# Graph stage a sample at a time, with the two VectorE chains interleaved and two small steps moved to VectorE

## The chip, the cores and the metric

One core of one Trainium2 chip runs the whole program. The metric is the device time of one execution in microseconds (us). Engines in the profile: PE is TensorE (PEld its weight loads), DVE VectorE, ACT ScalarE, POOL GpSimd, SP SyncE, which only issues transfers here. Lines (L1235) are those of the kernel before.

## The reference, cut to what matters

x has 8 samples of 1024 rows of 256 float32. Four residual layers follow each other: graph attention, a mixture of eight expert feed-forward layers, a graph convolution, a state-space (scan) layer. The change touches only the third, with what it takes from the second and gives to the fourth:

```python
x = x + _L0_ffn_ref(_layernorm(x), ...)       # two experts' results per row, weighted
# graph convolution:
deg_inv_sqrt = jnp.where(deg > 0, jax.lax.rsqrt(deg), 0.0)
norm_adj = adj * deg_inv_sqrt[:, None] * deg_inv_sqrt[None, :]
support = jnp.einsum('bni,io->bno', layernorm(x), weight)
x = x + jnp.einsum('nm,bmo->bno', norm_adj, support) + bias
x = x + _L1_ffn_ref(_layernorm(x), ...)       # needs layernorm(x), kept transposed
```

## The kernel before

The stages run one after another: attention, routing, experts, then `graph_phase` (L1051), then the scan stage. A stage starts when the one before is done on every engine.

`graph_phase` works on tiles of 128 rows by 256 columns, 64 in all, 8 to a sample. Before the change it takes samples in pairs: four blocks of `TP` = 16 tiles. Every engine runs the same list of turns; in turn u each step handles the tile that `LAG` says (`item`, `turns`), so a step with lag 7 in turn 20 handles tile 13. `blocks` writes the turns out for blocks 0 and 1 and the last ones, and puts those between into a `Fori` loop, which runs once. Each engine executes its steps in the order of its tuple in `turns(...)`, and waits at semaphores.

For each tile:

- **gather** (GpSimd, lag 0, L1190): two indirect transfers bring the two experts' rows into `gat` (4 buffers).
- **sum** (lag 3): VectorE forms `ta` = x1 + w0 * gat0 (L1292) and `x2` = ta + w1 * gat1 (L1296), then `statistics`: moments (bn_stats, L1272), mean and variance (bn_aggr, L1275). An empty instruction (`sem_inc(s_tick)`) stands between the last two. GpSimd then runs `scale`: variance + epsilon (`ve`, L1177), power -0.5 (`rstd`, L1179), and after it adds the bias: `x2b` = x2 + bias (L1199).
- **norm** (VectorE, lag 4, L1282): `xn` = (x2 - mean) * rstd.
- **turn** (lag 5): TensorE transposes `xn` (L1214) into `ps_tp`, ScalarE copies it to `xnT` (L1258).
- **support** (lag 6): TensorE multiplies with the weight (L1221); **keep** (lag 7): ScalarE scales and copies to `sup` (L1253). SyncE issues the next load of x1 at the last tile of a block (L1149).
- **product** (lag 24): TensorE multiplies the transposed adjacency with `sup` (L1235). Both samples of the pair stand side by side, so a matmul has 512 columns. One output tile pair takes two turns: four matmuls in each.
- **x3** (lag 26): VectorE adds the product to `x2b` (L1308) and runs `statistics` on it; GpSimd runs `scale`.
- **norm4**, **turn4** (lags 27, 28): normalise (L1282), transpose (L1214), copy to `xT4` (L1263). SyncE stores `x3` (L1155, once for a pair, 256 KB) and the transposed tile (L1157, 128 KB). In its queue each store waits behind those before it.

The steps of one engine, in the order of a turn, are for VectorE: norm, sum, norm4, x3; for GpSimd: gather, scale of x3, scale of sum and bias; for TensorE: product, turn, support, turn4; for SyncE: keep (the load), turn4 (the stores); for ScalarE: keep, turn, turn4.

Of the kernel before, what the change touches and what calls it, by code (L numbers as in the profile page):

```python
# [7 lines left out]
I32 = mybir.dt.int32  # L8
# [4 lines left out]
P = 128  # L13
# [1037 lines left out]
def graph_phase(nc, life, keep, dinv, x1_d, y_d, adjT, weight, bias, x3_d, xn4T_d):  # L1051
# [9 lines left out]
    NP2 = T // N // 2  # L1061
    TP = 2 * NT
    EPS = 1e-5
    LAG = dict(sum=3, norm=4, turn=5, support=6, keep=7, product=24, x3=26, norm4=27, turn4=28)
    with ExitStack() as ctx:
# [5 lines left out]
        neghalf = m.sb("neghalf", [P, 1])  # L1071
        x1s = m.sb("x1", [P, 2, TP, C])
        gi = m.sb("gi", [P, 2, 2, TP], I32)
        wt = m.sb("wt", [P, 2, 2, TP])
# [3 lines left out]
        x2b = m.sb("x2b", [P, 2, TP, C])  # L1078
# [8 lines left out]
        mv = [m.sb(f"mv{k}", [P, 2, 2]) for k in range(2)]  # L1087
        ve = [m.sb(f"ve{k}", [P, 2]) for k in range(2)]
# [11 lines left out]
        x1_v = x1_d.rearrange("(b q t p) c -> b p (q t) c", p=P, q=2, t=NT)  # L1100
        x3_v = x3_d.rearrange("(b q t p) c -> b t p q c", p=P, q=2, t=NT)
        xT_v = xn4T_d.rearrange("k p (b i n) -> b i p k n", n=P, i=TP)


        def blocks(eng, body):

            body(0, 0)
            body(1, 1)
# [3 lines left out]
            body(NP2, 0)  # L1112
            body(NP2 + 1, 1)

        def item(p, slot, u, step):

            back, i = divmod(LAG.get(step, 0) - u + TP - 1, TP)
            i = TP - 1 - i
            if isinstance(p, int) and not 0 <= p - back < NP2:
                return None  # L1120
            return p - back if back else p, (slot - back) % 2, i

        def turns(eng, steps):

            def body(p, slot):
                for u in range(TP):
# [4 lines left out]
            blocks(eng, body)  # L1131

        @block.sync
        def _(sp):
# [10 lines left out]
            def load(p, q, i):  # L1145

                if i == TP - 1 and not (isinstance(p, int) and p + 2 >= NP2):
                    sp.wait_ge(s_x2, p * TP + TP)
                    sp.dma_start(x1s[:, q], x1_v[bass.ds(p + 2, 1)].rearrange("o p t c -> p (o t) c")).then_inc(s_x[q], 16)  # L1149

            def store(p, q, i):
                n, r = i // 2, i % 2
                if r == 0:
                    sp.wait_ge(s_x3, p * TP + i + 2)
                    sp.dma_start(x3_v[bass.ds(p, 1), n].rearrange("o p q c -> p (o q) c"), x3[:, n % 2]).then_inc(s_st[n % 2], 16)  # L1155
                sp.wait_ge(s_xT[1], p * TP + i + 3)
                sp.dma_start(xT_v[bass.ds(p, 1), r * NT + n].rearrange("o p k n -> p (o k) n"),  # L1157
                             xT4[:, i % 4, :].rearrange("p (k n) -> p k n", k=KC)).then_inc(s_s[i % 4], 16)
            turns(sp, (("keep", load), ("turn4", store)))
            for q in range(2):  # L1160
                sp.wait_ge(s_st[q], 16 + 16 * NP2 * NT // 2)
            for q in range(4):
                sp.wait_ge(s_s[q], 16 + 16 * NP2 * TP // 4)

        @block.gpsimd
        def _(pool):
            pool.sem_inc(s_x2b, 2)
# [4 lines left out]
            def scale(k, p, i):  # L1172

                s = i % 2
                pool.wait_ge(s_mv[k], p * TP + i + 1)
                pool.sem_inc(s_pt, 1)
                nc.gpsimd.tensor_scalar(ve[k][:, s:s + 1], mv[k][:, s, 1:2], EPS, None, ALU.add).then_inc(s_ve[k], 1)  # L1177
                pool.wait_ge(s_ve[k], p * TP + i + 1)
                nc.gpsimd.tensor_tensor(rstd[k][:, s:s + 1], ve[k][:, s:s + 1], neghalf[:, :], ALU.pow).then_inc(s_rstd[k], 1)  # L1179

            def gather(p, q, i):
                if i == 0:
                    nc.gpsimd.tensor_copy(gi[:, q], gidx[:, :, bass.ds(p * TP, TP)]).then_inc(s_gi, 1)
                    pool.wait_ge(s_gi, p + 1)
                    pool.sem_inc(s_pt, 1)
                if not (isinstance(p, int) and p * TP + i < 4):
                    pool.wait_ge(s_x2, p * TP + i - 3)
# [5 lines left out]
            def after_sum(p, q, i):  # L1193
                scale(0, p, i)
                if i == 0 and isinstance(p, int) and p == 0:
                    pool.wait_ge(s_c, 32)
                if not (isinstance(p, int) and p < 2):
                    pool.wait_ge(s_x3, (p - 2) * TP + 2 * (i % NT) + i // NT + 1)
                nc.gpsimd.tensor_tensor(x2b[:, q, i, :], x2[:, i % 2, :], bias_bc[:, :], ALU.add).then_inc(s_x2b, 1)  # L1199

            turns(pool, (("gather", gather), ("x3", lambda p, q, i: scale(1, p, i)), ("sum", after_sum)))

        @block.tensor
        def _(pe):
# [5 lines left out]
            def turn(k, src, dst, p, i):  # L1210
                pe.wait_ge(s_xn[k], p * TP + i + 1)
                pe.wait_ge(s_xT[k], p * TP + i + 1)
# [4 lines left out]
            def support(p, q, i):  # L1217
                pe.wait_ge(s_xT[0], p * TP + i + 3)
                pe.wait_ge(s_sup, p * TP + i + 1)
# [5 lines left out]
            def product(p, q, i):  # L1225

                n, half = i // 2, i % 2
                if i == 0:
                    pe.wait_ge(s_sup, p * TP + TP + 2)
                    if isinstance(p, int) and p == 0:  # L1230
                        pe.wait_ge(s_aT, 16)
                if half == 0 and not (isinstance(p, int) and p * NT + n < 2):
                    pe.wait_ge(s_x3, p * TP + 2 * n - 2)
                for mt in range(half * NT // 2, (half + 1) * NT // 2):
                    last = nc.tensor.matmul(ps_o[:, n % 2, :], aT[:, mt, n * P:n * P + P],  # L1235
                                            sup[:, q, mt, :, :].rearrange("p q c -> p (q c)"), start=(mt == 0), stop=(mt == NT - 1))
                if half == 1:
                    last.then_inc(s_po, 1)
# [5 lines left out]
        def _(act):  # L1244
# [4 lines left out]
            def keep_support(p, q, i):  # L1249
                act.wait_ge(s_sp, p * TP + i + 1)  # L1250
                if i == 0 and not (isinstance(p, int) and p < 2):
                    act.wait_ge(s_po, (p - 1) * NT)
                nc.scalar.activation(sup[:, q, i % NT, i // NT, :], ps_s[:, i % 2, 0:C], ACT.Copy,  # L1253
                                     scale=dinv[:, i % NT:i % NT + 1]).then_inc(s_sup, 1)

            def copy_turned(p, q, i):
                act.wait_ge(s_tp[0], p * TP + i + 3)
                nc.scalar.activation(xnT[:, i % 2, :], ps_tp[:, i % 2, 0:C], ACT.Copy).then_inc(s_xT[0], 1)  # L1258

            def copy_turned4(p, q, i):  # L1260
                act.wait_ge(s_tp[1], p * TP + i + 3)
                act.wait_ge(s_s[i % 4], p * (16 * TP // 4) + 16 * (i // 4 + 1))
# [1026 lines left out]
```

## Time and profile before

| | us |
|---|---|
| median of 3 runs | 5547.47 |
| lowest, highest | 5508.63, 5554.25 |
| profiled execution | 5545.39 |
| its span on the core | 5543.4 |

Busy shares of the span: TensorE 86%, VectorE 71%, ScalarE 69%, GpSimd 65%; mean granted TensorE clock 0.930. They are means over stages with different limits, most of all of the long scan stage. The graph stage is the part from about 1350 to 1802 us. In the timeline each row is one instruction, or several alike, with its start, its length, and in brackets how long the engine had been idle and what ended that. A row's start to the next row's start is a better price than its length.

### The profile page before, as it was taken

To read this page: it belongs to the slowest core of one execution; us is meant where nothing else is said; L and a number is where in the kernel's file an instruction comes from. 1 tells how busy PE (TensorE), PEld (TensorE's weight loads), DVE (VectorE), ACT (ScalarE), POOL (GpSimd) and SP (SyncE) were. 2 spreads that over 40 slices of the span, in tenths; PEclk is the share of its full clock that TensorE was granted. 3 is DMA by queue.
4 is the path that set the end of the run, shared out by engine and by line. 5 is a ranking of instruction groups with operands and counts; after the bars stand their busy time and mean duration, and the time that the engine had idled before them with its cause. 6 is when DMAs were issued, how large, how long until landed. Compare 5 with 4: busy or idle time off the path is not lost. (4 is left out here: it accounts for less than half of the span.)

```text
span 5543.4 us, 99071 instructions
## 1 busy us (share of the span) xinstructions
PE 4761.5 (86%) x27620; PEld 3681.2 (66%) x27620; DVE 3920.1 (71%) x5075; ACT 3819.6 (69%) x7601; POOL 3602.0 (65%) x3203
## 2 busy tenths in 40 slices
PE   7888689997788688898888898888889899888887
PEld 5777477776344367677666776766767667676676
DVE  7777621111554588887887978888788788888887
ACT  5555032221111689898898889889889889988896
POOL 1111021101873478798888888888889889888898
PEclk9999769998799799899999999999999999999999
DMA  1111232212332223223232222232322223222232
GB/s 68 48 48 56 95 43 66 61 52 94 86 102 74 59 72 92 83 85 88 77 92 84 79 91 83 87 90 80 91 76 90 87 81 94 80 87 89 75 94 75
DMA packets 284362, 437.08 MB, mean 79 GB/s; under 512 B 35837, under 2 KB 129917, under 8 KB 283165
## 3 DMA queue, kind: packets, MB, share of 16 engines
q1 hardware_dynamic: 273821, 403.43, 23.4%
q0 software_dynamic: 9984, 27.28, 2.8%
q8 instruction: 221, 3.62, 0.3%
q14 instruction: 336, 2.75, 0.2%
HBM read 377.12 MB, written 53.48 MB: 78 GB/s over the span
## 5 line engine op out<-in xcount | busy, mean ns | idle before, releaser
L1861 POOL TENSOR_TENSOR mb_hC<-mb_h,mb_C 128x512 f32<-128x512 f32 x2048 | 2623.3, 1311 | 513.8 <-PE mb_ps_y L1608 480.7
L1990 ACT ACTIVATE mb_dA<-mb_delta,mb_A 128x512 f32<-128x512 f32 x1664 | 1176.5, 715 | 124.4 <-DVE mb_h L2153 121.4
L1608 PE MATMUL mb_ps_y<-mb_ident,mb_hC 128*128 128x128 f32 x8192 | 1240.4, 279 | 16.3 <-POOL mb_hC L1861 15.7
L1958 ACT ACTIVATE mb_X<-mb_duT,mb_Bt 128x256 f32<-128x256 f32 x2496 | 1161.8, 499 | 0.1
L1589 PE MATMUL mb_ps_d<-mb_ident,mb_X 128*128 128x128 f32 x4992 | 878.9, 287 | 317.7 <-DVE mb_h L2153 268.5
L1589 PEld LDWEIGHTS mb_ps_d<-mb_ident,mb_X 128*128 128x128 f32 x4992 | 615.8, 146 | 747.5 <-DVE mb_h L2153 462.1
L2153 DVE TENSOR_TENSOR_SCAN mb_h<-mb_dA,mb_hl,mb_ps_d 128x512 f32<-128x512 f32 x832 | 1022.0, 1263 | 97.8 <-PE mb_ps_d L1591 64.0
L2153 DVE TENSOR_TENSOR_SCAN mb_h<-mb_dA,mb_ps_d 128x512 f32<-128x512 f32 x832 | 973.1, 1203 | 113.5 <-PE mb_ps_d L1591 89.6
L1608 PEld LDWEIGHTS mb_ps_y<-mb_ident,mb_hC 128*128 128x128 f32 x8192 | 991.4, 145 | 58.5 <-POOL mb_hC L1861 26.0
L1591 PE MATMUL mb_ps_d<-mb_diagB,mb_duT 128*128 128x128 f32 x3328 | 667.3, 283 | 0.0
L1591 PEld LDWEIGHTS mb_ps_d<-mb_diagB,mb_duT 128*128 128x128 f32 x3328 | 526.9, 200 | 0.0
L1853 POOL TENSOR_TENSOR mb_dBu<-mb_du,mb_B 128x512 f32<-128x512 f32 x384 | 492.5, 1290 | 39.4 <-DVE mb_du L2126 35.4
L1016 ACT ACTIVATE ex_hT<-ex_ps,ex_b1c 128x307 f32<-128x307 f32 x256 | 132.5, 517 | 406.4 <-PE ex_ps L976 406.4
L1572 PE MATMUL mb_ps_a<-mb_xT,fused_wf 128*128 128x512 f32 x632 | 341.6, 624 | 51.4 <-DVE mb_u L2092 38.0
L951 POOL DMA_INDIRECT ex_xg<-xn_dram,tab_table x80 | 76.1, 951 | 475.8 <-PE ex_ps_tp L966 264.4
L2153 DVE TENSOR_TENSOR_SCAN mb_h<-mb_ps_d,mb_hl,mb_dBu 128x512 f32<-128x512 f32 x192 | 240.3, 1267 | 84.1 <-POOL mb_dBu L1853 41.8
L222 POOL TENSOR_SCALAR att_ve<-att_mv 128x1 f32<-128x1 f32 x64 | 37.8, 591 | 389.4 <-DVE att_mv L470 389.4
L1654 PE MATMUL mb_ps_b<-fused_wc,mb_z 128*128 128x256 f32 x1024 | 285.7, 385 | 1.6 <-DVE mb_o L2136 0.9
L1993 ACT ACTIVATE mb_ps_d<-mb_delta,mb_A 128x512 f32<-128x512 f32 x384 | 262.8, 684 | 30.2 <-DVE mb_h L2153 28.8
L2153 DVE TENSOR_TENSOR_SCAN mb_h<-mb_ps_d,mb_dBu 128x512 f32<-128x512 f32 x192 | 229.0, 1207 | 72.5 <-ACT mb_ps_d L1993 47.5
L1235 PE MATMUL gr_ps_o<-gr_sup,gr_aT 128*128 128x512 f32 x512 | 250.6, 635 | 34.4 <-DVE gr_x L1308 34.4
L986 PE MATMUL ex_ps<-ew_w,ex_hT 128*128 128x256 f32 (+1 forms) x1280 | 278.2, 380 | 0.6 <-ACT ex_hT L1016 0.6
(252 smaller groups left out, 7282.4 us busy)
## 6 DMA issues: line engine op xcount, KB each, us to landing
mb_C<-mb_BC_dram SPq DMA_DIRECT2D x1024, 256.0 KB, 3.2
ew_w<-in_L_ffn_w_dram SPq DMA_DIRECT2D x16, 1024.0 KB, 7.6
mb_B<-mb_BC_dram SPq DMA_DIRECT2D x48, 256.0 KB, 3.6
y_dram<-ex_o SPq DMA_DIRECT2D x72, 128.0 KB, 1.7
att_x<-in_x_dram SPq DMA_DIRECT2D x8, 1024.0 KB, 5.7
x_dram<-att_x SPq DMA_DIRECT2D x64, 128.0 KB, 1.7
xn_dram<-att_xn SPq DMA_DIRECT2D x64, 128.0 KB, 1.8
gr_x<-x_dram SPq DMA_DIRECT2D x4, 2048.0 KB, 13.5
```

The costliest lines, as they stand in the source:

```text
L986: last = nc.tensor.matmul(ps2[0:n, r % 2, 0:C], hT[:, j, r * P:r * P + n], w2s[:, q, j, :], start=(j == 0), stop=(j == KH - 1))
L1572: return T_.matmul(bank[:, :], wf[:, k, n * P:n * P + P], xT[:, slot, k, :], start=(k == 0), stop=(k == KC - 1))
L1589: T_.transpose(ps_d[:, m % RB, q * P:q * P + P], X[:, (g * 2 * NZ + z_state(p, s)) % RX, q, i * P:i * P + P], ident[:, :])
L1591: last = T_.matmul(ps_d[:, m % RB, q * P:q * P + P], duT[:, turned(g, p), q, i * P:i * P + P], diagB[:, hf, q - NA, ZS.index(s), :], start ...
L1608: last = T_.matmul(ps_y[:, i, q * P:q * P + P], hC[:, m % RC, q * P:q * P + P], ident[:, :], is_transpose=True, start=False, stop=(s == NS ...
L1654: last = T_.matmul(ps_b[:, t * C:t * C + C], z[:, k, (2 * s + t) * P:(2 * s + t) * P + P], wc[:, k, :], start=(k == 0), stop=(k == KD - 1))
L1853: G(dBu[:, n % RP, :], du[:, p * NT + i, :], Bb[:, PS.index(s), :], ALU.mult).then_inc(s_bu, 1)
L1861: G(hC[:, m % RC, :], h[:, m % RH, :], Cb[:, s % NC, :], ALU.mult).then_inc(s_hc, 1)
L1958: S(X[:, (g * 2 * NZ + n) % RX, q, :], duT[:, turned(g, p), q, :], ACT.Copy, scale=Bt[:, hf, q, s:s + 1]).then_inc(s_xa, 1)
L1990: S(dA[:, m % RA, :], delta[:, g * NI + t, :], ACT.Exp, scale=A[:, g * NI + t, s:s + 1]).then_inc(s_da, 1)
L1993: S(ps_d[:, m % RB, :], delta[:, g * NI + t, :], ACT.Exp, scale=A[:, g * NI + t, s:s + 1]).then_inc(s_da, 1)
L2153: V.tensor_tensor_scan(out=h[:, m % RH, :], data0=dA[:, m % RA, :] if s in ZS else ps_d[:, m % RB, :], data1=ps_d[:, m % RB, :] if s in ZS ...
```

## The change

- The stage takes one sample at a time: blocks of 8 tiles, `NB` = 8 blocks. A product makes one tile of 256 columns with eight matmuls in one turn. `LAG`: product 24 to 16, x3 26 to 17, norm4 27 to 18, turn4 28 to 19. The x1 load is 1 MB for each sample; x3 is stored per tile (128 KB).
- The turns are all written out; the loop is gone.
- Epsilon (L1177) and bias (L1199) are done on VectorE; GpSimd's `scale` is the power alone.
- VectorE's two chains (of a tile after `x2`, of a tile after `x3`) are laced: their instructions alternate, each with one wait of its own, and the empty instruction is gone.

```diff
-    LAG = dict(sum=3, norm=4, turn=5, support=6, keep=7, product=24, x3=26, norm4=27, turn4=28)
+    LAG = dict(sum=3, norm=4, turn=5, support=6, keep=7, product=16, x3=17, norm4=18, turn4=19)
...
-        x1s = m.sb("x1", [P, 2, TP, C])
+        x1s = m.sb("x1", [P, 2, NT, C])
...
-        sup = m.sb("sup", [P, 2, NT, 2, C])
-        x3 = m.sb("x3", [P, 2, 2, C])
+        sup = m.sb("sup", [P, 2, NT, C])
+        x3 = m.sb("x3", [P, 2, C])
...
-            with eng.Fori(0, NP2 // 2 - 1) as k:
-                body(k * 2 + 2, 0)
-                body(k * 2 + 3, 1)
...
+            for p in range(NB + 3):
+                body(p, p % 2)
...
             def store(p, q, i):
...
+                sp.wait_ge(s_x3, p * NT + i + 1)
+                sp.dma_start(x3_v[bass.ds(p, 1), i].rearrange("o p c -> p (o c)"), x3[:, i % 2, :]).then_inc(s_st[i % 2], 16)
+                sp.wait_ge(s_xT[1], p * NT + i + 3)
+                sp.dma_start(xT_v[bass.ds(p, 1), i].rearrange("o p k n -> p (o k) n"),
...
             def scale(k, p, i):
...
-                nc.gpsimd.tensor_scalar(ve[k][:, s:s + 1], mv[k][:, s, 1:2], EPS, None, ALU.add).then_inc(s_ve[k], 1)
...
-                nc.gpsimd.tensor_tensor(x2b[:, q, i, :], x2[:, i % 2, :], bias_bc[:, :], ALU.add).then_inc(s_x2b, 1)
...
             def product(p, q, i):
...
+                if not (isinstance(p, int) and p * NT + i < 2):
+                    pe.wait_ge(s_x3, p * NT + i - 1)
+                for mt in range(NT):
+                    last = nc.tensor.matmul(ps_o[:, i % 2, 0:C], aT[:, mt, i * P:i * P + P], sup[:, q, mt, :],
+                                            start=(mt == 0), stop=(mt == NT - 1))
+                last.then_inc(s_po, 1)
...
             def add_graph(p, q, i):
...
+                dve.wait_ge(s_po, p * NT + i + 1)
+                dve.wait_ge(s_st[i % 2], p * (8 * NT) + 16 * (i // 2 + 1))
+                dve.wait_ge(s_x2b, p * NT + i + 1)
...
-            turns(dve, (("norm", lambda p, q, i: normalise(0, x2[:, i % 2, :], xn[:, i % 2, :], p, i)), ("sum", add_experts),
-                        ("norm4", lambda p, q, i: normalise(1, x3[:, i // 2 % 2, i % 2, :], xn4[:, i % 2, :], p, i)),
-                        ("x3", add_graph)))
...
+            turns(dve, (("norm", lambda p, q, i: normalise(0, x2[:, i % 2, :], xn[:, i % 2, :], p, i)),
+                        ("norm4", lambda p, q, i: normalise(1, x3[:, i % 2, :], xn4[:, i % 2, :], p, i)),
+                        ("x3", add_graph), ("sum", first_expert), of(1, moments), ("sum", second_expert), of(1, mean),
+                        of(0, moments), of(1, variance), ("sum", add_bias), of(0, mean), of(0, variance)))
```

`of(k, step)` runs a step for the tile of `sum` (k = 0) or of `x3` (k = 1). `moments`, `mean` and `variance` are bn_stats, bn_aggr and the epsilon add.

## Rows read from the trace of the kernel before

**Rows 1.** stretch with all steps: busy us of PE, PEld, DVE, ACT, POOL; clock, DMA, GB/s
```profile
1469.00:1705.00 236.00, 202.96 (x614) 106.90 (x613) 139.69 (x350) 42.79 (x113) 172.90 (x272) 0.93 0.36 93
```

**Rows 2.** timeline, one full turn: start, length, engine, line, operation, [idle before <-releaser]
```profile
1564.00 0.74 DVE L1282 TENSOR_SCALAR gr_xn<-gr_x,gr_mv,gr_rstd 128x256 f32<-128x256 f32 x1 [2.04 <-POOL gr_rstd L1179]
...
1564.66 0.47 DVE L1292 SCALAR_TENSOR_TENSOR gr_ta<-gr_gat,gr_wt,gr_x 128x256 f32<-128x256 f32 x1
...
1565.68 0.43 DVE L1272 BATCH_NORM_STATS2 gr_st<-gr_x 128x6 f32<-128x256 f32 x1
...
1566.40 0.41 DVE L1282 TENSOR_SCALAR gr_xn<-gr_x,gr_mv,gr_rstd 128x256 f32<-128x256 f32 x1
...
1566.73 0.47 DVE L1308 SCALAR_TENSOR_TENSOR gr_x<-gr_ps_o,keep_dinv,gr_x2b 128x256 f32<-128x256 f32 x1
...
1567.82 0.18 DVE L1275 BATCH_NORM_AGGREGATE gr_mv<-gr_st 128x2 f32<-128x6 f32 x1 [0.15 <-DVE gr_st L1272]
...
1568.20 0.23 POOL L1177 TENSOR_SCALAR gr_ve<-gr_mv 128x1 f32<-128x1 f32 x1 [0.86 <-DVE gr_mv L1275]
...
1569.37 0.57 POOL L1179 TENSOR_TENSOR gr_rstd<-gr_ve,gr_neghalf 128x1 f32<-128x1 f32 x1
...
1570.04 0.74 DVE L1282 TENSOR_SCALAR gr_xn<-gr_x,gr_mv,gr_rstd 128x256 f32<-128x256 f32 x1 [2.04 <-POOL gr_rstd L1179]
```

**Rows 3.** timeline, GpSimd in one early turn, before products start
```profile
1392.04 1.33 POOL L1190 DMA_INDIRECT gr_gat<-y_dram,gr_gi  x1 [0.17 <-issue]
...
1394.64 0.26 POOL L1177 TENSOR_SCALAR gr_ve<-gr_mv 128x1 f32<-128x1 f32 x1
...
1396.42 1.33 POOL L1190 DMA_INDIRECT gr_gat<-y_dram,gr_gi  x1 [0.17 <-issue]
```

**Rows 4.** timeline, TensorE in several stretches, and the issue of a transposed store
```profile
1099.80 33.83 PE L986 MATMUL ex_ps<-ew_w,ex_hT 128*128 128x256 f32 x156
...
1451.79 5.50 PE L1235 MATMUL gr_ps_o<-gr_sup,gr_aT 128*128 128x512 f32 x8
...
1715.41 1.03 PE L1221 MATMUL gr_ps_s<-gr_w,gr_xnT 128*128 128x256 f32 x4
1716.28 0.38 PE L1214 MATMUL gr_ps_t<-gr_ident,gr_xn 128*128 128x128 f32 x2
...
1726.37 0.38 PE L1214 MATMUL gr_ps_t<-gr_ident,gr_xn 128*128 128x128 f32 x2
1726.59 3.60 PE L1235 MATMUL gr_ps_o<-gr_sup,gr_aT 128*128 128x512 f32 x8
1730.02 0.38 PE L1214 MATMUL gr_ps_t<-gr_ident,gr_xn 128*128 128x128 f32 x2
...
1730.85 4.03 SPq L1157 DMA_DIRECT2D xn4T_dram<-gr_xT  x2
...
1792.14 0.60 PE L1214 MATMUL gr_ps_t<-gr_ident,gr_xn 128*128 128x128 f32 x4
```

**Rows 5.** timeline, first load, first use, and first load of the scan stage
```profile
1350.76 0.47 SPq L1141 DMA_DIRECT2D gr_x<-x_dram  x1
...
1366.09 0.18 DVE L1289 COPY gr_wt<-keep_wk 128x32 f32<-128x32 f32 x1 [19.45 <-DMA gr_x<-x_dram]
...
1802.21 0.38 SPq L1482 DMA_DIRECT2D mb_xp<-in_L_ffn_W_xprojT_dram  x1
```

**Rows 6.** groups of VectorE by line and shape: count, busy us, mean ns, idle before
```profile
L1037 DVE TENSOR_TENSOR ex_o<-ex_ps,ew_b 128x256 f32<-128x256 f32 x72 | 30.6, 425 | 253.2 <-PE ex_ps L986 253.2
...
L441 DVE TENSOR_SCALAR att_nmx<-att_mx 128x1 f32<-128x1 f32 x64 | 9.8, 154 | 2.2
```

**Rows 7.** the page's DMA issues: count, KB each, median us from issue to landing
```profile
att_x<-in_x_dram SPq DMA_DIRECT2D x8, 1024.0 KB, 5.7
x_dram<-att_x SPq DMA_DIRECT2D x64, 128.0 KB, 1.7
...
x_dram<-gr_x SPq DMA_DIRECT2D x32, 256.0 KB, 3.3
```

More of the change, by code:

```diff
@@ L1125, in body @@
             def body(p, slot):
-                for u in range(TP):
+                for u in range(NT):
                     for name, step in steps:
@@ L1130, in body @@
                             step(*what)
-            blocks(eng, body)
+            blocks(body)
         @block.sync
@@ L1191, in gather @@
                                             in_offset=bass.IndirectOffsetOnAxis(ap=gi[:, q, k, i:i + 1], axis=0)).then_inc(s_g[i % 4], 16)
[L1193 to L1198, printed above, removed]
-                nc.gpsimd.tensor_tensor(x2b[:, q, i, :], x2[:, i % 2, :], bias_bc[:, :], ALU.add).then_inc(s_x2b, 1)
-            turns(pool, (("gather", gather), ("x3", lambda p, q, i: scale(1, p, i)), ("sum", after_sum)))
+            turns(pool, (("gather", gather), ("x3", lambda p, q, i: scale(1, p, i)), ("sum", lambda p, q, i: scale(0, p, i))))
         @block.tensor
@@ L1225, in product @@
             def product(p, q, i):
-                n, half = i // 2, i % 2
                 if i == 0:
-                    pe.wait_ge(s_sup, p * TP + TP + 2)
+                    pe.wait_ge(s_sup, p * NT + NT + 2)
                     if isinstance(p, int) and p == 0:
                         pe.wait_ge(s_aT, 16)
[L1232 to L1238, printed above, removed]
+                if not (isinstance(p, int) and p * NT + i < 2):
[4 more added lines that the diff above has]
+                last.then_inc(s_po, 1)
             turns(pe, (("product", product), ("turn", lambda p, q, i: turn(0, xn, ps_tp, p, i)), ("support", support),
@@ new lines, in mean, with variance, of @@
+            def mean(k, p, i):
+                dve.wait_ge(s_bn[k], p * NT + i + 1)
+                V.bn_aggr(mv[k][:, i % 2, :], st[k][:, i % 2, :]).then_inc(s_mv[k], 1)
+            def variance(k, p, i):
+                dve.wait_ge(s_mv[k], p * NT + i + 1)
+                V.tensor_scalar(ve[k][:, i % 2:i % 2 + 1], mv[k][:, i % 2, 1:2], EPS, None, ALU.add).then_inc(s_ve[k], 1)
+            def of(k, step):
+                return (("sum", "x3")[k], lambda p, q, i: step(k, p, i))
+            turns(dve, (("norm", lambda p, q, i: normalise(0, x2[:, i % 2, :], xn[:, i % 2, :], p, i)),
+                        ("norm4", lambda p, q, i: normalise(1, x3[:, i % 2, :], xn4[:, i % 2, :], p, i)),
+                        ("x3", add_graph), ("sum", first_expert), of(1, moments), ("sum", second_expert), of(1, mean),
+                        of(0, moments), of(1, variance), ("sum", add_bias), of(0, mean), of(0, variance)))
```

116 lines of the change are left out of this document (48 added, 68 removed).

## The prediction

> **What bounds the kernel now.** I read the page first: one core, span 5543.4 us, and behind the graph stage a long scan stage whose input has the same layout in both kernels. So only the graph stage can change the time. It runs from its first load (1350.76) to the first load of the scan stage (1802.21) [rows 5]: 451 us. In the stretch in which all its steps run [rows 1], TensorE is 86% busy, but at granted clock 0.93, and VectorE 59%. Neither is full, so a chain of waits sets the pace. The timeline of one turn [rows 2] shows it. Normalise to normalise is 6.04 us (1564.00 to 1570.04). VectorE works until its second variance (L1275, 1567.82 + 0.18 = 1568.00), then sits idle 2.04 us, while GpSimd does epsilon, power, epsilon, power; the last power ends at 1569.94, and VectorE starts 0.10 later. Two chains of small steps stand end to end: 4.0 us of VectorE plus 2.04 of GpSimd. The 39 turns of [rows 1] take 236 us, 6.05 each. This stretch holds the loop and turns outside it, so the loop itself costs nothing that taking it away could give back.
>
> Before products start, a turn is 4.38 us (gather to gather, 1392.04 to 1396.42) and GpSimd is never idle but for issue [rows 3]. At the end, without gathers, TensorE sets the pace at 3.65 us: product 3.43, second turning 0.22 [rows 4].
>
> **How many turns.** Before, the last product of 64 half products is in turn 87 (lag 24), now in turn 79 (lag 16). The turns removed all come from the cheap start: the first product moves from turn 24 to turn 16. Turns are numbered by the tile gathered in them; adding begins in turn 3 in both.
>
> **The start.** x1 of a sample is 1 MB instead of 2 MB. Before, 15.3 us pass from issue to the first use (1350.76 to 1366.09) [rows 5]. Bounds: 5.7 us, the 1 MB load of the attention stage [rows 7], and 15.3 (the gathers decide). I take 9.3, since half the bytes must go and gathers share the engines: first sum at 1360.1.
>
> **Turns 3 to 14.** GpSimd loses epsilon and bias. From gather to epsilon stays 2.60 us; epsilon, power, bias and gap, 1.78 us (1394.64 to 1396.42), become the power alone, 0.57, and the gap, 0.17 [rows 2, 3]. New turn 3.34 us. VectorE's chain here is normalise 0.33, first expert 0.51, second 0.51, moments 0.35, bias 0.34, mean 0.21, variance 0.15, signal, power and signal 0.87 = 3.27 (worked out below), just under it; with nothing overlapped it is 3.9. Twelve turns at 3.34 = 40.1: turn 15, and with it about the first product (TensorE runs almost a turn ahead), at 1400.2. Before: 1451.79 [rows 4].
>
> **A full turn on VectorE.** Its price rests on how instructions follow each other [rows 2]. Where the next needs nothing fresh, it starts 0.08 before the end (0.41 long, next after 0.33). Where it needs the one just before, it starts 0.03 after (two multiply-adds in 1.02 us, 0.48 each). Mean after moments waits 0.15, with the empty instruction that the change drops. Lacing turns nearly all pairs into the first kind. Two operations are new: VectorE's epsilon, 128x1, 0.154 us by the nearest row, and the bias add, 0.425 by a 128x256 add that reads PSUM [rows 6]. Lower bounds for them: hidden wholly; upper: their full length plus 0.03. In order: normalise 0.33, normalise4 0.33, x3 0.39, first expert 0.39, moments 0.35, second expert 0.40, mean 0.14, moments 0.35, epsilon 0.10, bias 0.34, mean 0.21 (its epsilon depends on it), epsilon 0.15, signal to GpSimd 0.20 (1568.00 to 1568.20), power 0.57, signal back 0.10: **4.35 us**. With no overlap at all and 0.03 after each of twelve instructions it is 5.43. Of these, 0.87 is idle where 2.04 was.
>
> The 0.74 of normalise in [rows 2] against 0.41 of normalise4: the first runs while GpSimd adds the bias. That add leaves GpSimd, so I count 0.41; if another GpSimd instruction meets it, up to 0.33 is back, and the loop is 5.76 at most. The Trainium skill (SBUF — State Buffer, Who interferes with whom) says that VectorE and GpSimd share a port pair as an exclusive lock, taken also by a VectorE instruction with two SBUF inputs against a GpSimd read. By it the moved bias add holds back the power of the other chain, which is issued just then, some 0.2 us; the sum would be 4.5 instead of 4.35, still below TensorE's turn.
>
> **A full turn on GpSimd.** Two gathers 2.60, two powers 1.14, gap 0.17: 3.9 us, under both others.
>
> **A full turn on TensorE.** A product is now 8 matmuls of 256 columns instead of 4 of 512: the profile books each as two records, so 16 instead of 8, with 16 weight loads. The nearest row is the experts' stream of 128x256: 156 in 33.83 us, 0.217 each [rows 4], so 3.45 against 3.43. First turning 0.22 (two records, like the second), support 0.87 (1715.41 to 1716.28), second turning 0.22: **4.75 us**. That is above 4.35, so TensorE becomes the bound. Never waiting long, it should be granted full clock; before, it fell in turns after a wait (0.93) [rows 1]. The first product found it at the lower level: 5.50 us instead of 3.60 [rows 4]; I count 6.4 us for that whole turn.
>
> **Waits that move.** x3 (lag 17) reads the product of the turn before, and product t waits for x3 of t-2: one turn of slack, no cost. Two others matter.
> First, x3(t+2) needs buffer t%2 back: store t has landed. SyncE issues it behind the transposed store of t-1, which waits for the copy of TensorE's last step of the turn just before. From that step's start to that issue is 0.83 us (1730.02 to 1730.85) [rows 4], so 0.61 from TensorE's turn end; an issue more, 0.5; landing 1.7 us for 128 KB, 3.3 for 256 KB [rows 7]: x3 starts 2.8 to 4.4 us after TensorE's turn end. TensorE wants it, 0.5 long, one turn later: up to 4.2 is free. I take 3.1, no cost. Queued behind the waiting x3 is all of VectorE's turn, 4.35 us to the next x3.
> Second, SyncE issues the next 1 MB load ahead of a store. Six loads are in turns 14, 22, ... 54; five fall among stores. The store then lands with or after the load: 1.6 + 5.7 = 7.3 us at worst, 3.1 over the limit; at best none. I take 2.3 each: 11.5 us.
> ScalarE's first support copy of a sample waits for a product of its own turn, which frees the buffer; behind it stand copies that follow that product on TensorE anyway. Cost nothing; uncovered, one product, 3.4 us, six times.
>
> **The sum.** 1400.2 + 6.4 (turn 16) + 53 x 4.75 (turns 17 to 69, with turning and support) 251.8 + 10 x 3.67 (products without them) 36.7 + loads 11.5 = 1706.6. After the last product came x3, normalise, turning, copy, store: 1792.14 to 1802.21, 10.1 us [rows 4, 5]; now one tile less waits, but the store wait is new: 10.1 again. Stage end 1716.7 instead of 1802.2, gain 85.5. The profiled execution took 5545.4 us (2 more than its span), so 5460. It lies 2 us below the median 5547.5.
>
> **Rivals.**
> *VectorE with GpSimd stays the bound* (full turn above 4.75). For: the loop's signals and the lengths of new instructions are borrowed; twelve waits of their own, and normalise may meet a gather. Against: 0.4 us of slack. Midway between 4.75 and 5.76, 5.2 us: 53 x 0.45 = 24 more, 4 more at the start, less 8 of the load stalls, which such a loop hides: 5480.
> *The store wait is the bound.* Two turns hold x3 0.5, TensorE's turn 4.75 and the delay d: turn = (5.25 + d)/2. Under the load of gathers d could be 6.3: 5.8 us, 56 more, less the 11.5 counted: 5504. Against: 1.7 us for 128 KB.
> *The change does not do what it says*: laced instructions still each wait 0.15 and the GpSimd hop stays long, turn 6.05: 53 x 1.3 = 69 more, less 11.5: 5517, all gain from the shorter start. Against: 2.04 us of GpSimd steps are down to one power.
> *Slower: TensorE pays by the matmul, not by the column.* If a 256-column record took the 0.43 us of a 512-column one (3.43 / 8), each product is 3.44 longer: 63 x 3.44 = 217, less stalls: 5665. It overturns the gain once a record takes above 0.30 us (85.5 / (63 x 16) = 0.085 over 0.217). Against: the experts' row. The Trainium skill (TensorE: Matmul & The Clock Gate, Back-to-back issue gap) says that weight loads and matmuls together set the spacing; by that rule doubled loads could cost something.
>
> **How the numbers follow.** TensorE-bound as forecast 0.57, VectorE loop 0.25, store wait 0.10, nothing from the lacing 0.05, per-matmul price 0.03. Range: down to 5425, that is no load stall and the early load (15 less), and part of the spread of the runs, one of which was 39 below the median; up to 5500, the unlaced loop of 5.43 (36 more). This leaves out most of the last three cases. Faster by over 1% (below 5492; 1% is about what a measurement of this kernel can tell from no change): 0.57, most of 0.25, a part of 0.10: 0.83. Within 1%: 0.14. Slower: 0.03.
>
> **What would show it.** First sum near 1360; gathers 3.3 us apart before products; products' starts 4.75 apart, records 0.217 apart, clock near 1.0; VectorE idle before x3 (on a store) rather than before normalise; TensorE stalls of 2 to 3 us once in eight turns; scan stage starting near 1717. Wrong, if normalise still waits for the power with TensorE idle, or if x3 waits every turn for a store while TensorE idles.

## The result and the profile after

| | before | after |
|---|---|---|
| median of 4 runs, us | 5538.20 | 5473.84 |
| lowest, highest | 5508.63, 5554.25 | 5447.89, 5481.89 |
| ratio, 95% interval | | 0.9890 (0.9852 to 0.9928) |
| profiled execution (span) | 5545.39 (5543.4) | 5481.89 (5480.0) |
| graph stage in it | 451.4 | 410.2 |
| from there to the end of the span's work (scan stage) | 3741.2 | 3718.4 |

The changed kernel is about 1.1% faster (0.7% when it was measured again, below). I forecast 5460, between 5425 and 5500, but the graph stage gained 41 us where I had forecast 85.5. The 22.8 us of the scan stage, whose code is the same, I do not put down to the change: over thirteen profiles of this study that stage took 3696.5 to 3741.7 us, whatever the graph stage was. So from here on the graph stage is what is compared, in four parts: from the first x1 load to the first sum, to the first record of the first product, to the last record of the last product, and to the scan stage's first load.

Line numbers are now those of the changed kernel: L1262 first expert, L1268 second, L1275 bias, L1281 x3, L1286 moments, L1290 mean, L1294 epsilon, L1253 normalise, L1167 power, L1214 product, L1194 turning, L1201 support, L1143 load of x1, L1147 store of x3, L1149 transposed store.

Windows view of the changed kernel, the stretch with products and gathers (columns as in [rows 1]):

```profile
1409.00:1700.00 291.00, 259.44 (x1215) 220.71 (x1214) 176.10 (x613) 56.18 (x149) 156.76 (x204) 0.94 0.41 106
```

TensorE is 89% busy, but at clock 0.94; "never waiting long" did not come about. The waits view of the same stretch (engine, line, what it waited for: total us, times, longest):

```profile
DVE gr_x L1281 <- issue: 49.9, 14, 7.6
DVE gr_xn L1253 <- POOL gr_rstd L1167: 37.6, 52, 1.7
DVE gr_x L1281 <- DMA x_dram<-gr_x: 15.3, 4, 4.9
...
PE gr_ps_o L1214 <- DVE gr_x L1281: 31.6, 16, 6.1
```

VectorE waits twice: 0.7 us a turn for the power, which is what is left of that wait with the chains laced, and 65 us in 18 places before x3. TensorE waits for just that x3, 31.6 us in 16 places. The timeline shows both, and the start (start, length, engine, line, operation, [idle before <-releaser]):

```profile
1351.40 0.43 SPq L1135 DMA_DIRECT2D gr_x<-x_dram  x1
1351.87 0.58 SPq L1136 DMA_DIRECT2D gr_aT<-in_adjT_dram  x1
1352.50 2.87 SPq L1137 DMA_DIRECT2D gr_x<-x_dram  x1
...
1360.59 0.53 DVE L1262 SCALAR_TENSOR_TENSOR gr_ta<-gr_gat,gr_wt,gr_x 128x256 f32<-128x256 f32 x1 [1.22 <-DMA gr_gat<-y_dram,gr_gi]
...
1367.62 0.99 POOL L1178 DMA_INDIRECT gr_gat<-y_dram,gr_gi  x1 [0.18 <-issue]
...
1370.81 1.13 POOL L1178 DMA_INDIRECT gr_gat<-y_dram,gr_gi  x1 [0.19 <-issue]
...
1386.37 0.48 DVE L1262 SCALAR_TENSOR_TENSOR gr_ta<-gr_gat,gr_wt,gr_x 128x256 f32<-128x256 f32 x1 [0.70 <-DMA gr_gat<-y_dram,gr_gi]
...
1396.58 0.18 DVE L1259 COPY gr_wt<-keep_wk 128x16 f32<-128x16 f32 x1 [6.99 <-DMA gr_x<-x_dram]
1396.79 0.48 DVE L1262 SCALAR_TENSOR_TENSOR gr_ta<-gr_gat,gr_wt,gr_x 128x256 f32<-128x256 f32 x1
...
1408.46 5.20 PE L1214 MATMUL gr_ps_o<-gr_sup,gr_aT 128*128 128x256 f32 x16
...
1414.58 0.59 PE L1214 MATMUL gr_ps_o<-gr_sup,gr_aT 128*128 128x256 f32 x2
...
1486.69 0.48 DVE L1281 SCALAR_TENSOR_TENSOR gr_x<-gr_ps_o,keep_dinv,gr_x2b 128x256 f32<-128x256 f32 x1 [0.81 <-PE gr_ps_o L1214]
...
1487.49 3.62 PE L1214 MATMUL gr_ps_o<-gr_sup,gr_aT 128*128 128x256 f32 x16
...
1488.52 0.47 SPq L1143 DMA_DIRECT2D gr_x<-x_dram  x1
...
1489.04 0.73 SPq L1147 DMA_DIRECT2D x_dram<-gr_x  x1
...
1496.99 0.48 DVE L1281 SCALAR_TENSOR_TENSOR gr_x<-gr_ps_o,keep_dinv,gr_x2b 128x256 f32<-128x256 f32 x1 [6.08 <-issue]
...
1497.53 5.12 PE L1214 MATMUL gr_ps_o<-gr_sup,gr_aT 128*128 128x256 f32 x16 [5.11 <-DVE gr_x L1281]
...
1500.42 0.79 DVE L1253 TENSOR_SCALAR gr_xn<-gr_x,gr_mv,gr_rstd 128x256 f32<-128x256 f32 x2 [0.70 <-POOL gr_rstd L1167]
...
1501.13 0.47 DVE L1281 SCALAR_TENSOR_TENSOR gr_x<-gr_ps_o,keep_dinv,gr_x2b 128x256 f32<-128x256 f32 x1
...
1503.79 2.54 PE L1214 MATMUL gr_ps_o<-gr_sup,gr_aT 128*128 128x256 f32 x11
...
1761.63 0.38 SPq L1468 DMA_DIRECT2D mb_xp<-in_L_ffn_W_xprojT_dram  x1
```

Read it in four places.

- **Start** [rows 5]: first sum 9.2 us after the first load's issue (1351.40 to 1360.59).
- **Early turn** [rows 3]: gather to gather 3.19 us (1367.62 to 1370.81) where nothing is late. Four of the first seven turns took 3.9 to 4.3 us from sum to sum, since the sum waited for its gather, as at 1386.37. And between tile 7 (1386.37) and tile 8 (1396.79) lie 10.4 us, not 3.2: tile 8 is the second sample's first, and its x1 was issued behind the 4 MB adjacency.
- **VectorE** [rows 2]: x3 to x3 without a wait for a store is 4.14 us (1496.99 to 1501.13), 0.70 of it idle for the power, where before it was 6.04 with 2.04.
- **TensorE** [rows 4]: 16 records in 3.62 us, but product starts at 1487.49, 1497.53, 1503.79: 16.30 for two turns. In between, the load went out at 1488.52 and the x3 store behind it at 1489.04. The x3 that needs this store's buffer starts at 1496.99, 7.95 after the store's issue. TensorE is idle 5.11 us, and the product after it takes 5.12 instead of 3.62.

Windows view of the changed kernel over that wait and the first 2.5 us after it:

```profile
1492.40:1497.50 5.10, 0.02 (x1) 0.00 (x0) 0.51 (x2) 0.38 (x1) 0.12 (x1) 0.95 0.71 232
1497.50:1500.00 2.50, 2.47 (x6) 2.02 (x7) 2.18 (x9) 0.00 (x0) 0.81 (x2) 0.50 0.01 3
```

While TensorE waits, the DMA engines are 71% busy and move 232 GB/s; when x3 goes on, they are done. And the product starts at clock 0.50, the 1.2 GHz level.

DMA view of the changed kernel, whole stage (out<-in, queue, operation, count, KB each, median us from issue to landing) [rows 7]:

```profile
x_dram<-gr_x SPq DMA_DIRECT2D x64, 128.0 KB, 2.7
...
gr_x<-x_dram SPq DMA_DIRECT2D x7, 1024.0 KB, 8.0
```

The store takes 2.7 us in the median, where I had taken 1.7; the load 8.0, where I had 5.7. The same view for the one store issued at 1489.04 (1488.9 to 1489.3):

```profile
x_dram<-gr_x SPq DMA_DIRECT2D x1, 128.0 KB, 7.9
```

It lands at 1496.9, and x3 starts at 1496.99: x3 waits for this store, which lands 0.4 us behind the load. The five stores issued right behind a load land after 7.0 to 8.9 us.

Groups by line of the changed kernel, 1409 to 1700 (count, busy us, mean ns) [rows 6]:

```profile
L1275 DVE TENSOR_TENSOR gr_x2b<-gr_x,gr_bias 128x256 f32<-128x256 f32 x51 | 21.2, 415 | 0.0
...
L1294 DVE TENSOR_SCALAR gr_ve<-gr_mv 128x1 f32<-128x1 f32 x100 | 14.5, 145 | 1.7
```

Timeline of a bias add and the power beside it, then the group of the powers of the last turns (1704 to 1760), where no bias is added:

```profile
1561.17 0.42 DVE L1275 TENSOR_TENSOR gr_x2b<-gr_x,gr_bias 128x256 f32<-128x256 f32 x1
...
1561.34 0.68 POOL L1167 TENSOR_TENSOR gr_rstd<-gr_ve,gr_neghalf 128x1 f32<-128x1 f32 x1 [0.51 <-DVE gr_ve L1294]
```

```profile
L1167 POOL TENSOR_TENSOR gr_rstd<-gr_ve,gr_neghalf 128x1 f32<-128x1 f32 x14 | 7.7, 548 | 47.7 <-DVE gr_ve L1294 47.7
```

The bias add takes 0.415 us (0.425 taken), the epsilon 0.145 (0.154 taken). Between 1409 and 1700 the 49 powers that run beside an add take 0.67 us in the mean, the 51 others 0.54. The Trainium skill (SBUF — State Buffer, Who interferes with whom) has the add hold a power back; the trace agrees, with about 0.12 us a turn, not the 0.2 that I worked out from it.

### The profile page after: what moved, and what is told of

Its sections match the earlier page's. It is cut to its first block and busy times, and to the rows that moved or that the text cites. A ratio compares the mean times of both kernels' runs of the same rounds, so it can differ in the third digit from the quotient of the medians.

```text
span 5480.0 us, 99852 instructions
## 1 busy us (share of the span) xinstructions
PE 4749.5 (87%) x28132; PEld 3779.1 (69%) x28132; DVE 3895.5 (71%) x5271; ACT 3816.2 (70%) x7601; POOL 3515.0 (64%) x3015
## 5 line engine op out<-in xcount | busy, mean ns | idle before, releaser
L1214 PE MATMUL gr_ps_o<-gr_sup,gr_aT 128*128 128x256 f32 x1024 | 247.8, 398 | 32.2 <-DVE gr_x L1281 32.2
```

## The experiments

My theory after the result: the missing 44 us are waits of x3 for its buffer, above all when the x3 store runs beside a 1 MB load, plus tile 8's late x1. Rivals: the order in SyncE's queue; 256-column products that are dear in themselves; VectorE's loop.

All stages side by side, in us (parts as said above; each from one profile, the figures good to about 0.1):

| kernel | to first sum | to first product | products | tail | stage | profiled execution |
|---|---|---|---|---|---|---|
| forecast | 9.3 | 40.1 | 306.4 | 10.1 | 365.9 | 5460 |
| before | 15.5 | 85.5 | 339.9 | 10.5 | 451.4 | 5545.4 |
| after | 9.2 | 47.9 | 343.6 | 9.5 | 410.2 | 5481.9 |
| after, again (e12) | 9.2 | 43.6 | 330.5 | 9.6 | 392.9 | 5459.7 |
| four x3 buffers (e1) | 9.2 | 47.5 | 294.1 | 6.8 | 357.6 | 5428.3 |
| load on ScalarE's queue (e2) | 9.8 | 43.9 | 337.1 | 9.6 | 400.4 | 5476.3 |
| second x1 load first (e3) | 8.8 | 44.6 | 339.2 | 9.5 | 402.1 | 5491.0 |
| e1 + e3 (e4) | 9.0 | 42.7 | 293.2 | 6.8 | 351.7 | 5446.9 |
| pairs, laced (e5) | 15.0 | 66.9 | 284.9 | 9.6 | 376.4 | 5428.2 |
| one sample, not laced (e8) | 10.5 | 50.3 | 385.3 | 9.9 | 456.0 | 5505.2 |
| e1, chains one after the other (e6) | 9.9 | 47.5 | 326.1 | 6.8 | 390.3 | 5479.8 |
| load cut in tiles (e9) | 9.0 | 46.3 | 315.8 | 9.2 | 380.2 | 5469.4 |
| e4, one turn earlier (e10) | 8.9 | 39.7 | 295.1 | 6.8 | 350.5 | 5400.8 |
| x3 store a step sooner (e11) | 9.6 | 46.9 | 305.1 | 6.8 | 368.4 | 5433.1 |

### Four buffers for x3

```diff
-        x3 = m.sb("x3", [P, 2, C])
+        x3 = m.sb("x3", [P, 4, C])
...
-                dve.wait_ge(s_st[i % 2], p * (8 * NT) + 16 * (i // 2 + 1))
+                dve.wait_ge(s_st[i % 4], p * (4 * NT) + 16 * (i // 4 + 1))
```

> The changed kernel with four x3 buffers instead of two, so that x3 of tile t waits for the store of t-4, not t-2. The graph stage (its first load to the first load of the scan stage) was 451.4 us before and is 410.2 after. Theory A (x3 waits for a store that stands behind a 1 MB load, and TensorE waits for x3): the five stalls of 6.8 to 9.3 us, 37.5 in all, go; x3 starts stay 4.76 apart through the loads; stage about 370. Rival B (the load slows TensorE's clock or the gathers, and the store wait only shows beside it): five stalls stay, on gathers, stage above 400. The wait for the second x1 load early in the stage (7.3 us) stays in both.

The windows view and the timeline of x3 in this kernel:

```profile
1409.00:1650.00 241.00, 241.00 (x1211) 209.82 (x1210) 177.42 (x617) 56.05 (x148) 156.49 (x205) 1.00 0.50 128
```

```profile
1479.82 0.48 DVE L1281 SCALAR_TENSOR_TENSOR gr_x<-gr_ps_o,keep_dinv,gr_x2b 128x256 f32<-128x256 f32 x1
...
1484.71 0.48 DVE L1281 SCALAR_TENSOR_TENSOR gr_x<-gr_ps_o,keep_dinv,gr_x2b 128x256 f32<-128x256 f32 x1
...
1489.34 0.48 DVE L1281 SCALAR_TENSOR_TENSOR gr_x<-gr_ps_o,keep_dinv,gr_x2b 128x256 f32<-128x256 f32 x1
...
1494.09 0.48 DVE L1281 SCALAR_TENSOR_TENSOR gr_x<-gr_ps_o,keep_dinv,gr_x2b 128x256 f32<-128x256 f32 x1
```

TensorE is busy all 241 us at clock 1.00; x3 to x3 is 4.76 us (three turns in 14.27). With the same loads in flight, more buffers alone take 49.5 us from the products' part (343.6 to 294.1) and 2.7 from the tail. The stores beside a load are as late as they were: in this trace they land after 8.2 to 9.0 us. Only x3 no longer waits for them. So the wait for the store's buffer was the whole loss in this part, and products of 256 columns are not dear: without loads' stalls my terms give 306.4 - 11.5 = 294.9. The stage is 12 us shorter than the 370 that I expected, since the waits without a load went as well.

### The load on another queue, in another order, or in pieces

The load of x1 issued by ScalarE:

```diff
-            turns(sp, (("keep", load), ("turn4", store)))
+            turns(sp, (("turn4", store),))
...
-            turns(act, (("keep", keep_support),
+            turns(act, (("keep", load), ("keep", keep_support),
```

> The changed kernel with the 1 MB loads of x1 for samples 2 to 7 issued by ScalarE instead of SyncE; stores stay on SyncE, two x3 buffers. Theory Q (the store is late because it is behind the load in one queue): the store of that turn lands in about 2.7 us as the others do, stalls go, stage about 373. Rival D (the load keeps the shared DMA engines busy whatever queue it came from): the store still lands 6 to 8 us after issue and the five stalls stay nearly whole, stage above 400. In between: the queues take turns, the store lands in 4 to 5 us, stage 380 to 395.

Timeline of this kernel at such a load, then its DMA view for the store shown (1485.3 to 1485.7):

```profile
1484.72 0.37 ACTq L1247 DMA_DIRECT2D gr_x<-x_dram  x1
...
1485.54 0.47 SPq L1147 DMA_DIRECT2D x_dram<-gr_x  x1
...
1492.40 0.48 DVE L1287 SCALAR_TENSOR_TENSOR gr_x<-gr_ps_o,keep_dinv,gr_x2b 128x256 f32<-128x256 f32 x1 [4.32 <-issue]
```

```profile
x_dram<-gr_x SPq DMA_DIRECT2D x1, 128.0 KB, 6.8
```

The store no longer stands behind the load in its queue, yet it lands after 6.8 us, and x3 starts 6.86 us after its issue; the five such stores land after 6.8 to 9.2 us. 400.4 lies between the two profiles of the unchanged queue (392.9 and 410.2). So the load's place in SyncE's queue isn't the cause. What the two queues still share is the DMA engines, 94% busy from 1486.00 to 1492.30 in this trace and 15% in the 2.7 us behind. How they hold the store, by their bandwidth or by the order in which they finish transfers, no run here shows.

The load of one sample as eight of 128 KB, one in each turn:

```diff
-                if i == NT - 1 and not (isinstance(p, int) and p + 2 >= NB):
-                    sp.wait_ge(s_x2, p * NT + NT)
-                    sp.dma_start(x1s[:, q], ...
+                if p + 2 < NB:
+                    sp.wait_ge(s_x2, p * NT + i + 1)
+                    sp.dma_start(x1s[:, q, i], x1_v[p + 2, :, i]).then_inc(s_x[q], 16)
```

> The changed kernel (two x3 buffers) with each 1 MB load of x1 cut into eight loads of 128 KB, one a turn, ahead of that turn's store. The load on ScalarE's queue left the stalls in place, so the store was late because the DMA engines were busy with the load, from whatever queue. Theory: cut up, the load never holds them for long, the store lands in 3 to 4 us, the five stalls of 7 us go; if a store still passes the free 4.2 us after TensorE's turn end, a few tenths come back each turn. Stage 370 to 385. Rival (total traffic, not its bunching, delays the store): every turn a little longer, stage near 410.

Products' part 315.8 instead of 343.6 and 330.5. The same bytes, spread, cost much less. No x3 store lands later than 5.1 us after its issue now, but x3 still waits for its buffer in 23 places, 42.2 us in all (1409 to 1700), and 21.7 us over the four buffers remain.

The x3 store issued in the turn of its normalise, ahead of the previous tile's transposed store:

```diff
-    LAG = dict(... norm4=18, turn4=19)
+    LAG = dict(... norm4=18, turn4=19, store3=18)
...
-            turns(sp, (("keep", load), ("turn4", store)))
+            turns(sp, (("keep", load), ("store3", store3), ("turn4", store)))
```

> The changed kernel with two x3 buffers, but SyncE issues the store of x3 tile t a turn sooner, before it waits for the transposed tile t-1 (it waits for t-2). Theory (half of the delay of 9.5 us behind a load, and of the 4 us of others, is SyncE's place in the order): the store goes out about 4 us sooner, other waits of x3 vanish, a load stalls TensorE 1 to 2 us instead of 7; stage 365 to 375 with no further buffer. Rival (landing under load is all of it): stage above 395.

Waits view, 1409 to 1660:

```profile
DVE gr_x L1283 <- DMA x_dram<-gr_x: 25.8, 6, 5.8
...
PE gr_ps_o L1216 <- DVE gr_x L1283: 7.9, 6, 2.2
```

18 waits of 65 us became six of 25.8, and of these only 7.9 reach TensorE. The stage is 368.4. In the products' part a store that is issued about a turn sooner gives 38.5 us (25.4 against the changed kernel's second profile), where two more buffers give 49.5 (36.4): some three quarters. SyncE's order does count, then: not the load ahead of the store, but the store's own wait behind the transposed store.

### The second x1 load ahead of the adjacency

```diff
-            sp.dma_start(aT[:, :, :], adjT.rearrange("(t p) n -> p t n", p=P)).then_inc(s_aT, 16)
             sp.dma_start(x1s[:, 1], x1_v[1]).then_inc(s_x[1], 16)
+            sp.dma_start(aT[:, :, :], adjT.rearrange("(t p) n -> p t n", p=P)).then_inc(s_aT, 16)
```

> The changed kernel with the load of the second sample's x1 issued before the 4 MB adjacency instead of after it. Theory (the first expert of tile 8 waits for that load, which stands behind the adjacency): the 10.4 us between the first-expert instructions of tiles 7 and 8 become 3.2, the first product starts 7 us earlier, stage 403. Rival (the adjacency then lands too late for the first product, turn 16, or the gathers are what is late): first product starts as late as it does now, stage 410.

```profile
1388.18 0.48 DVE L1262 SCALAR_TENSOR_TENSOR gr_ta<-gr_gat,gr_wt,gr_x 128x256 f32<-128x256 f32 x1 [1.00 <-DMA gr_gat<-y_dram,gr_gi]
...
1392.17 0.48 DVE L1262 SCALAR_TENSOR_TENSOR gr_ta<-gr_gat,gr_wt,gr_x 128x256 f32<-128x256 f32 x1 [0.75 <-DMA gr_gat<-y_dram,gr_gi]
```

In the timeline of this kernel tile 7 to tile 8 is 3.99 us instead of 10.42, so the wait for x1 is gone. But the first nine turns now take 3.2 to 5.4 us, as sums wait for gathers, and the part is 44.6, against 47.9 and 43.6 without the edit. Alone it gives nothing that can be told from two executions of the same code, and that the stage is the 403 that I expected is luck: only 3.3 of the 8 us come from the start. With four buffers the part is 4.8 shorter (47.5 to 42.7), about as much as two profiles of the changed kernel differ by (4.3).

> Four x3 buffers and the second x1 load first. If the two effects are separate and both lie on the path: stage 410 - 37.5 - 7.3 = 365, near the 366 of the prediction, and 45 us less than the changed kernel in the time too: about 0.981 of the kernel before. If the freed turns only expose another wait (gathers, VectorE, the clock): stage 380 or more, ratio 0.985 or more.

Both together: 5433.15 us median against 5539.61, ratio 0.9799 (0.9761 to 0.9836). The interval lies wholly under that of the change as it stands. The stage is 351.7 where I had expected 365, again because the short waits went too.

### Each part of the change alone

The kernel before with VectorE's laced chains, bias and epsilon on VectorE, but samples still in pairs:

```diff
-            turns(dve, (("norm", lambda p, q, i: normalise(0, ...)), ("sum", add_experts),
-                        ("norm4", lambda p, q, i: normalise(1, x3[:, i // 2 % 2, i % 2, :], ...)),
-                        ("x3", add_graph)))
+            turns(dve, (("norm", lambda p, q, i: normalise(0, ...)),
+                        ("norm4", lambda p, q, i: normalise(1, x3[:, i // 2 % 2, i % 2, :], ...)),
+                        ("x3", add_graph), ("sum", first_expert), of(1, moments), ("sum", second_expert), of(1, mean),
+                        of(0, moments), of(1, variance), ("sum", add_bias), of(0, mean), of(0, variance)))
```

> The kernel before (pairs of samples, loop, lags 24 and 26, x3 stored per pair) with only the VectorE part of the change: epsilon and bias on VectorE, the two chains laced, GpSimd left with the power. Theory A (the store wait is a price of taking one sample at a time, since two x3 buffers then cover two tiles where they covered four): no long stall at the loads. 15.5 us to the first sum, 21 turns of 3.2 to the first product, 46 turns of 4.75, 18 of 3.65, tail 10: stage about 380, which is less than the changed kernel's 410 though it has nine more turns. Rival B (the gain is in taking a sample at a time, VectorE's part gives little): stage above 420.

Its windows view and its waits, 1435 to 1690:

```profile
1435.00:1690.00 255.00, 253.38 (x824) 136.56 (x823) 169.55 (x580) 53.98 (x142) 137.94 (x182) 1.00 0.42 105
```

```profile
DVE gr_xn L1263 <- PE gr_ps_t L1202: 42.7, 43, 3.1
...
DVE gr_x L1293 <- DMA x_dram<-gr_x: 5.9, 1, 5.9
...
PE gr_ps_o L1223 <- DVE gr_x L1293: 1.6, 1, 1.6
```

TensorE is 99% busy at clock 1.00, and x3 waits once for a store, where the changed kernel has 18 waits before x3. The stage loses 75.0 us; ratio 0.9876 (0.9826 to 0.9926). The VectorE part alone, lacing and the two moved steps together, is worth as much as the whole change; its stage, 376.4, is even the shorter one. The four-buffer kernel (357.6) is 18.8 below it: that is what one sample at a time adds once x3 does not wait, by single profiles.

The changed kernel with the VectorE and GpSimd work of before (`scale` with epsilon, then bias, on GpSimd; the chains not laced):

```diff
+                nc.gpsimd.tensor_scalar(ve[k][:, s:s + 1], mv[k][:, s, 1:2], EPS, None, ALU.add).then_inc(s_ve[k], 1)
...
+                nc.gpsimd.tensor_tensor(x2b[:, q, i, :], x2[:, i % 2, :], bias_bc[:, :], ALU.add).then_inc(s_x2b, 1)
...
+            turns(dve, (("norm", ...), ("sum", add_experts), ("norm4", ...), ("x3", add_graph)))
```

> The changed kernel with VectorE's and GpSimd's work as before (epsilon and bias on GpSimd, chains one after the other): the sample-at-a-time part alone. Theory A: the chain of VectorE and GpSimd sets 6.05 us a turn again, and 4.38 before products; a turn that long hides most of a store behind a load (slack 6.9 us instead of 4.2). 9.2 + 52.6 + 54 x 6.05 + 10 x 3.67 + 9.5 = 435, and up to 15 for stalls: 435 to 450 beside 451 before and 410 after. Rival B: stage near 410.

Waits view, 1412 to 1740:

```profile
DVE gr_xn L1272 <- POOL gr_rstd L1171: 106.0, 51, 3.6
DVE gr_x L1295 <- DMA x_dram<-gr_x: 18.4, 5, 4.5
...
PE gr_ps_o L1226 <- DVE gr_x L1295: 63.2, 38, 5.6
```

456.0 us, 4.6 more than before and above the 435 to 450 that I expected. The start gains 40 (first product 60.8 after the first load instead of 101.0), and the products' part loses 45. The power wait is 2.1 us in each of 51 turns, as before. By the x3 starts in the timelines 49 turns of this part now take about 6.05 us or more, where before 40 did, and most of the others take 3.65: some 22 us, since the turns taken away were all early ones and gathers now run beside more products. The rest, some 24, is waits for stores, 18.4 of it in five waits at the loads: a turn of 6.05 us hides less of a late store than I thought. So the parts don't add up: -75.0 and +4.6 alone, -41.2 and -58.5 in two profiles together. Of the 40 us that one sample at a time gives at the start, half goes back into longer turns, and the stores take the rest while there are two buffers.

The four-buffer kernel with the two chains one after the other instead of laced:

```diff
-                        ("x3", add_graph), ("sum", first_expert), of(1, moments), ("sum", second_expert), of(1, mean), ...
+                        ("sum", first_expert), ("sum", second_expert), of(0, moments), of(0, mean), of(0, variance), ("sum", add_bias),
+                        ("norm4", ...), ("x3", add_graph), of(1, moments), of(1, mean), of(1, variance)))
```

> Four x3 buffers, epsilon and bias on VectorE, but its two chains one after the other (the x2 chain, then normalise4 and the x3 chain); the laced version of this had stage 357.6. Theory: GpSimd's two powers then both wait for the last variance (GpSimd takes the x3 chain's first), so each turn ends with two powers and two signals, 1.4 us, on top of about 4.2 us of VectorE: turn 5.6, TensorE idle 0.8 of it, stage 357.6 + 53 x 0.85 = 402. Rival (moving epsilon and bias is what helped, the order is indifferent): TensorE still sets 4.76, stage about 360.

```profile
1562.83 0.47 DVE L1253 TENSOR_SCALAR gr_xn<-gr_x,gr_mv,gr_rstd 128x256 f32<-128x256 f32 x1 [1.20 <-POOL gr_rstd L1167]
...
1568.19 0.47 DVE L1253 TENSOR_SCALAR gr_xn<-gr_x,gr_mv,gr_rstd 128x256 f32<-128x256 f32 x1 [1.20 <-POOL gr_rstd L1167]
```

The timeline gives a turn of 5.36 us, 1.20 of it idle, against 4.14 and 0.70 laced. The order alone is worth 32.7 us of stage (390.3 to 357.6), as TensorE sets the laced turn at 4.76. I had expected 5.6 and 402.

### The changed kernel again, and a turn less

> The changed kernel, nothing altered, timed again beside the kernel before. Its stage in the profile was 41 us shorter, its median 64 us. In ten profiles so far the scan stage behind it, the same code in all, took 3696 to 3742 us with no relation to the kernel. Theory (the real gain is that of the stage, the rest is that scatter): stage again about 410, ratio nearer 1 - 41/5540 = 0.9926 than 0.989. Rival (the scan stage really is faster behind the changed stage): ratio 0.988 or less, scan stage below 3720 again.

No edit. Median of 10 runs 5466.95 against 5507.88 (13 of before), ratio 0.9929 (0.9896 to 0.9963); it overlaps the first interval. The stage took 392.9 us, 17.3 less than in the first profile, with the same waits but shorter ones: tile 7 to tile 8 is 6.80 us instead of 10.42, and an x3 store lands in 2.3 us in the median instead of 2.7. I had expected 410 again. So a single stage of this kernel is known to some 17 us, and runs e2 and e3 lie inside that; the kernel before has one profile only. The ratio is what I expected if the scan stage is left out of account, but that stage was below 3720 again (3714.3), the sign of the rival. That it went from 3696.5 to 3741.7 over all kernels, with no order in it, speaks against the rival and does not rule it out.

The best kernel so far (e4), product to turn4 one turn earlier:

```diff
-    LAG = dict(... product=16, x3=17, norm4=18, turn4=19)
+    LAG = dict(... product=15, x3=16, norm4=17, turn4=18)
```

> Four x3 buffers, second x1 load first, and every step from the product on one turn earlier (lags 15 to 18). The first product needs support tile 7, kept in turn 14. Theory: one early turn of 3.1 us less, stage 351.7 - 3.1 = 348.6; TensorE sets 4.76 as before; ratio about 0.980. Rival (the adjacency, now landing last, or the support copy is just in time for turn 16 and late for 15): stage 351 or more.

The first product comes 3.0 us sooner, the products' part is 1.9 longer, the stage 350.5 instead of 351.7. Ratio 0.9814 (0.9757 to 0.9872): no difference from e4. All four runs (5435.31 at most) lie under all ten of the changed kernel beside them (5442.28 at least).

## Why the prediction came out as it did

- **What bounds it** (two chains of small steps end to end): right. The VectorE part of the change took 75.0 us of the stage with samples still in pairs; of the lacing by itself, with the steps already moved and four buffers, 32.7 are shown. What the moved steps give by themselves no run shows.
- **The start**: first sum 9.2, forecast 9.3. That was picked between 5.7 and 15.3, so that it came within 0.1 is luck.
- **Turns 3 to 14**: a turn of 3.19 against 3.34, right where no gather is late; the first seven came to 25.8 us instead of 23.4. And a term was missing: the second sample's x1 is issued behind the 4 MB adjacency, and tile 8 needs it. That is 7 us of the 7.8 by which the part overran. Run e3 shows that the gathers take much of it back when the load is not late.
- **A full turn on VectorE**: 4.14 against 4.35. The power and its two signals leave VectorE idle 0.70 instead of 0.87; the new instructions were priced within 0.01. The rival with this loop as the bound fell.
- **A full turn on TensorE**: 4.76 against 4.75, 16 records in 3.62; seen bare in the four-buffer kernel. The slower rival, by the matmul and not by the column, fell: twice the weight loads cost nothing.
- **First product**: 6.12 us (1408.46 to 1414.58, both in the timeline) against 6.4.
- **Waits that move**: this step failed by size. I had "1.6 + 5.7 = 7.3 us at worst", "at best none" and took 2.3 for each of five loads, 11.5. Measured: a store beside a load holds x3 until 7.95 after its issue; the two turns lose 16.30 - 2 x 4.76 = 6.8, of which 1.5 is the longer product at the lower clock. The five stalls at loads, read from the gaps between SyncE's store issues, are 9.3, 6.8, 6.7, 7.4 and 7.2: 37.4. The whole difference to four buffers is 49.5; the other 12 are shorter waits without a load (a store lands in 2.7, not 1.7, which eats nearly all of my slack of 4.2 - 3.1 = 1.1). The landing times were taken from quiet rows. The trace of before has such a store, issued at 1538.75, 0.54 us behind a 2 MB load (its DMA view, 1538.7 to 1538.8), and its wait for landing would have been the better bound:

```profile
x_dram<-gr_x SPq DMA_DIRECT2D x1, 256.0 KB, 9.6
```

- **Tail**: 9.5 against 10.1; with four buffers 6.8, so the store wait was in it.

The sum: -0.1 + 7.8 + 37.2 - 0.6 = 44.3 over the forecast stage. The time itself came only 22 over the 5460, since the scan stage happened to be 22.8 shorter than in the profile that I started from. The measured gain of the stage by itself puts the time at 5504, just over my range, and that of the second profile at 5487, inside it; that the time fell where it did is in part luck. The store-wait rival named the mechanism. Its 5504 is a coincidence: it had the wait in every turn, and it held above all at loads.

## What to carry to other kernels

Where a change halves a block and with it the buffers' slack, write down for each store the time from its issue to the next writer of its buffer, with the landing time taken while the largest load of the stage is in flight, not from a quiet row. If the slack is under that, add a buffer or issue the store earlier before anything else is tuned. And read the order of the first loads for who needs which next: a block half as long comes to its second load twice as early.

## What was not expected of the hardware

- A 128 KB store issued 0.5 us after a 1 MB load on the same queue held its buffer for 7.95 us, and 6.86 us when the load went out on another queue 0.8 us before it; the median landing of these stores was 2.7 and 2.6.
- After 5.11 us of idle TensorE the clock stood at 0.50 for 2.5 us and the product that began then took 5.12 us instead of 3.62, so this wait cost 6.8 where 5.1 showed.
- The same code had a graph stage of 410.2 and of 392.9 us; the scan stage, the same in all kernels, ran from 3696.5 to 3741.7.
- With four buffers TensorE was busy all of 241 us and its granted clock 1.00; with two it was busy 89% of 291 us, at 0.94.
- A power on GpSimd took 0.67 us beside VectorE's 128x256 add and 0.54 without it.
